# Reordering three pieces of work inside an attention loop: rank matmuls, a q/k copy and a bias addition

## The edit

On ScalarE the copy of the upper half of the next step's first q/k product moves ahead of the fourth head's exponentials; on VectorE its lower half moves ahead of the fourth head's reciprocals. On TensorE the rank matmuls move from behind the transposes of the context to behind the first output product, ahead of the first two heads' transposes; the list of jobs and VectorE's copy of the ranks follow. On GpSimd the output bias is added to the batch's input in step 0 of a batch instead of step 2.

```diff
-        JOBS = ("qa0", "out0", "qb0", "pc", "rk0", "qa1", "out1", "qb1", "px", "qa2", "v1a", "qb2", "v1b", "tf",
+        JOBS = ("qa0", "out0", "rk0", "qb0", "pc", "qa1", "out1", "qb1", "px", "qa2", "v1a", "qb2", "v1b", "tf",
                 "qa3", "v0a", "qb3", "v0b", "lg")
-        LAST = ("qa0", "out0", "qb0", "rk0", "qa1", "out1", "qb1", "qa2", "v1a", "qb2", "v1b", "tf", "lg")
+        LAST = ("qa0", "out0", "rk0", "qb0", "qa1", "out1", "qb1", "qa2", "v1a", "qb2", "v1b", "tf", "lg")
...
                 if gq == 0:
+                    add_b_out(b)
                     if not last:
                         twice_rstd(b + 2)
...
-                if gq == 2:
-                    add_b_out(b)
...
                 exponentials(n, 2)
+                if n + 1 < NQ:
+                    qk_high(n + 1, 0)
                 exponentials(n, 3)
                 if first:
                     split_hi(CO + gq, wo_in if gq == 0 else None)
-                if n + 1 < NQ:
-                    qk_high(n + 1, 0)
...
                 inverse_sums(n, 2)
-                inverse_sums(n, 3)
                 if n + 1 < NQ:
                     qk_low(n + 1, 0)
+                inverse_sums(n, 3)
                 if gq < 2 and not first:
                     residual(b - 1, gq, job(b, f"out{gq}"))
+                if gq == 0 and b >= 2:
+                    ranks(job(b, "rk0"))
...
-                if gq == 0 and b >= 2:
-                    ranks(job(b, "rk0"))
...
                     project_out(job(b, "out0"), 0, 1 - p)
+                if gq == 0 and b >= 2:
+                    pe.wait_ge(m_free, job(b, "rk0") - 1)
+                    rank(b - 2, bank_of(job(b, "rk0"))).then_inc(m_done, 1)
...
-                if gq == 0 and b >= 2:
-                    pe.wait_ge(m_free, job(b, "rk0") - 1)
-                    rank(b - 2, bank_of(job(b, "rk0"))).then_inc(m_done, 1)
```

## What the kernel has to compute

```python
x = x + xattn(layernorm(x), ctx)          # 8 x 256 x 256
x = x + ffn(layernorm(x))

# xattn: xn = layernorm(x) * gamma + beta
q = xn @ w_q;  k, v = split(context @ w_kv)        # 16 heads of 64
attn = softmax(q * SCALE @ k.T)
out = (attn @ v).reshape(B, SQ, INNER) @ w_out + b_out
return out * tanh(gate)

# ffn: top = argmax(x @ Wr + br) ; for each token its expert e
h1 = relu(x @ We1[e] + be1[e]);  oe = h1 @ We2[e] + be2[e]
```

## Baseline

| what | value |
| --- | --- |
| time, median of 3 (lowest to highest) | 587.33 us (587.17 to 587.60) |
| the profiled execution: time, span | 587.47 us, 585.7 us |
| PE busy | 526.2 us (90%) |
| DVE, ACT, POOL busy | 360.2, 302.0, 221.0 us |
| PE busy in 140-192, 192-244, 244-296 and 296-348 us | 50.14 us of 52 in each |
| PE busy in 400-440 us (between attention and experts) | 24.33 us of 40 |
| upper halves of q/k (ACT, L574), 64 of them | 611 ns each |
| lower halves of q/k (DVE, L770), 64 of them | 692 ns each |
| PE share of the chain that ended last | 73% |

### One profiled run, no edit

The page is one execution under the profiler, slowest core; times in us unless marked ns, Lnnn a source line. Parts: engine busy times, 40 slices in busy tenths (PEclk is TensorE's granted clock), DMA queues, the critical chain, the costliest instruction groups (busy, mean ns, idle before and its releaser), DMA issues.

```text
span 585.7 us, 11678 instructions
## 1 busy us (share of the span) xinstructions
PE 526.2 (90%) x4202; PEld 457.0 (78%) x4202; DVE 360.2 (61%) x869; ACT 302.0 (52%) x859; POOL 221.0 (38%) x268
## 2 busy tenths in 40 slices
PE   1698999999999999999999999999725999999995
PEld 1587888889788888878878887887624889999995
DVE  4266566665765675676576567557688555555552
ACT  3477667556666656665665676566851112211121
POOL 1465345332454443355344345424321123222232
PEclk9899999999999999999999999999956899999999
DMA  8600025000000000000000000102971011111100
GB/s 284 191 20 1 2 89 218 1 2 19 1 20 19 1 11 28 2 1 19 20 1 20 1 1 2 46 2 67 365 198 38 19 37 38 40 37 43 41 20 15
DMA packets 19750, 29.00 MB, mean 50 GB/s; under 512 B 2287, under 2 KB 15984, under 8 KB 19568
## 3 DMA queue, kind: packets, MB, share of 16 engines
q1 hardware_dynamic: 12672, 14.09, 8.0%
q10 hardware_dynamic: 5344, 9.96, 4.7%
q0 software_dynamic: 1680, 4.22, 2.0%
HBM read 22.06 MB, written 6.60 MB: 49 GB/s over the span
## 4 chain that ended last, share of the span: by engine, by line
PE 73%; ACT 11%; DVE 10%; DMA 2%; issue 2%; POOL 1%; SPq 0%; POOLq 0%; DVEq 0%; ACTq 0%
PE bank L1086 17%; PE bank L1088 15%; PE bank L1087 15%; PE bank L1139 7%; ACT p_sb L579 7%; PE bank L1152 7%; PE bank L1125 6%; DVE qk_lo_sb L770 3%; PE bank L1304 3%; ACT qk_hi_sb L574 2%; DVE w_lo L938 1%; PE bank L1175 1%; PE bank L1113 1%; DVE neg_max L775 1%; DMA w_lo<-in_w_q 1%
## 5 line engine op out<-in xcount | busy, mean ns | idle before, releaser
L474 POOL TENSOR_TENSOR p_sb<-p_sb,inv_sum 128x512 f32<-128x512 f32 x128 | 130.7, 1042 | 159.4 <-DVE inv_sum L781 159.3
L579 ACT ACTIVATE p_sb<-bank,neg_max 128x256 f32<-128x256 f32 x256 | 117.9, 479 | 37.1 <-DVE neg_max L775 37.1
L587 ACT ACTIVATE pt_sb<-bank 128x512 f32<-128x512 f32 x128 | 70.1, 604 | 72.7 <-PE bank L1139 72.5
L775 DVE TENSOR_REDUCE neg_max<-bank 128x2 f32<-128x512 f32 x128 | 81.3, 679 | 20.3 <-PE bank L1125 20.3
L770 DVE TENSOR_TENSOR qk_lo_sb<-bank,qk_hi_sb 128x512 fp32r<-128x512 f32 x64 | 44.3, 692 | 59.8 <-ACT qk_hi_sb L574 59.8
L677 ACT ACTIVATE h1t_hi<-bank 128x512 fp32r<-128x512 f32 x38 | 20.7, 596 | 104.1 <-PE bank L1304 104.1
L1139 PE MATMUL bank<-ident,p_sb 128*128 128x128 f32 x512 | 67.3, 274 | 1.3 <-DVE o_lo L788 0.5
L1152 PE MATMUL bank<-pt_sb,v_sb 128*64 128x256 f32 x512 | 62.3, 385 | 0.0
L1139 PEld LDWEIGHTS bank<-ident,p_sb 128*128 128x128 f32 x512 | 58.5, 142 | 4.4 <-POOL p_sb L474 1.4
L574 ACT ACTIVATE qk_hi_sb<-bank 128x512 fp32r<-128x512 f32 x64 | 39.1, 611 | 35.3 <-PE bank L1088 35.3
L579 ACT ACTIVATION_READ_ACCUMULATOR p_sb<-bank,neg_max 128x1 f32 x256 | 54.0, 211 | 0.0
(11 more groups left out here) (145 smaller groups left out, 1386.7 us busy)
## 6 DMA issues: line engine op xcount, KB each, us to landing
w_lo<-in_we ACTq DMA_DIRECT2D x4, 1024.0 KB, 8.5
w_lo<-in_we ACTq DMA_DIRECT2D x1, 4096.0 KB, 23.8
xg<-expert_rows SPq DMA_DIRECT2D x19, 129.5 KB, 2.1
c_in<-in_ctx SPq DMA_DIRECT2D x8, 256.0 KB, 2.6
expert_rows<-xn SPq DMA_DIRECT2D x5, 388.5 KB, 8.3
x_all<-in_x SPq DMA_DIRECT2D x1, 1792.0 KB, 11.3
x_all<-in_be ACTq DMA_DIRECT2D x1, 1536.0 KB, 7.9
w_lo<-in_w_q SPq DMA_DIRECT2D x2, 512.0 KB, 6.6
```

The lines of the kernel that those rows point to most:

```text
L474: g.tensor_tensor(pv, pv, rs, ALU.mult).then_inc(norm_done, 1)
L579: last = a.activation(p_sb[:, (h * TB + t) * S:(h * TB + t + 1) * S], s_ps[h][:, t * S:(t + 1) * S], ACT.Exp, bias=neg_max[:, h * TB + t:h ...
L587: a.activation(pt_sb[:, h * TB * S:(h + 1) * TB * S], t_ps[h % 2][:, :], ACT.Copy).then_inc(pt_done, 1)
L775: v.tensor_reduce(neg_max[:, h * TB:(h + 1) * TB], s_ps[h][:, :].rearrange("p (t k) -> p t k", t=TB), AX.X, ALU.max, negate=True).then_inc ...
```

## On the chip

New time over old: 0.9742, so faster.

The changed kernel takes 571.82 us (median of 4 runs, 571.19 to 572.65) against 587.25 us (median of 4, 586.82 to 587.60) for the kernel before. The ratio is 0.9742, 95% interval 0.9716 to 0.9768: 15.4 us faster, where 10.3 us were forecast. The ratios in this document are estimated from the single runs and can differ by some 0.2% from the quotient of two medians. In the profiled executions the span falls from 585.7 to 569.5 us.

The account below looks back on a forecast made before the run. TensorE was taken to bound the kernel from attention's second batch to its end, so only emptying its waits helps: 587.3 - 5.4 - 4.9 = 577.0 us, between 574.5 and 581.0 us 8 times in 10.

Parts of the forecast that it names:

- The direction and the two places: Attention, 40 to 420 us: faster by over 0.2% (chance 0.90); TensorE waits 5.4 us before projections, 4.9 before rank matmuls.
- the 0.9 us forecast: Third step of a batch: upper-half copy ahead of exponentials frees the bank about 0.9 us sooner, covering TensorE's 0.73 us wait.
- The price of a stop: TensorE's two waits in attention: removing them gains the idle time shown, 5.4 us and 4.9 us.
- The output bias: nothing: Output bias addition on GpSimd, 1.30 us: moving it gains nothing, as GpSimd idles in both places.
- No harm to the fourth head, no new wait: Third step's 0.64 us copy costs nothing; first step's second q/k product gets no wait. Rival: exponentials' delay, 596.8 us; slower, 0.04.
- All later work shifts with it: Work after attention: starts from the end of attention and shifts with it; no separate term in the sum.

## Review

### Why the prediction was right in direction and wrong in size

The kernel took 571.82 us instead of 587.25 us, 15.4 us less, where the forecast was 10.3 us less, 577.0 us. The main cause of the gain is that TensorE, which bounds the attention loop, no longer stops for the lower half of a q/k product that frees one of its two shared banks. The loop, from the first attend matmul of its first step to that of its last step but one, takes 353.4 us instead of 368.4 us: 15.0 us, nearly the whole gain. With the rank matmuls moved alone it was 6.5 us shorter; with the q/k copy (both its halves, which were not run apart) and the bias addition moved it was 8.8 us shorter.

Two steps of the forecast failed: that a stop costs the idle time shown, and that the output bias is worth nothing. Steps are measured here from the first attend matmul of the step before to their own.

**The direction and the two places: right.** The forecast named two stops, the rank matmuls in a batch's first step and the second q/k product in its third, and both are gone from the waits. It put the whole 5.4 us down to third steps; of the nine waits six, of 0.74 us, lie in the third steps of batches 1 to 6, one of 0.27 us in that of the last batch, and two of 0.36 us in the first batch's third and fourth steps. With the upper half's copy ahead of the fourth head's exponentials, that copy starts 4.26 us into the third step instead of 5.16, the 0.9 us forecast.

**The price of a stop: the term that was mis-sized.** The forecast took the idle time shown, 4.9 us before the rank matmuls and 5.4 us before q/k products, together 10.3 us. The steps measured gave more: five first steps shrank by 1.25 us each (6.2 us, for 4.9 shown); six third steps by 0.92 us, the last batch's by 0.54 and the first batch's third and fourth by 0.62 us each (7.3 us, for 5.4 shown; part of it needed the bias move, below). Idle time is counted from the modelled end of the matmul before, but the next matmul, when free, starts earlier. In the changed kernel the second product of a third step started 0.86 us after the transposes in front of it, 0.17 us before their record ended; in the kernel before it started 1.77 us after them. The delay is 0.91 us, of which 0.73 us was shown as idle. The rank wait works out the same way: its start was 1.58 us behind that of the context's transposes, 0.43 us when what followed them was free, so the delay was 1.15 us for 0.98 us shown. The ranks also fit 0.11 us better in the new place (0.36 us to the next start instead of 0.47). The transposes in front of the two stops, in the kernel before:

```profile
201.36 1.03 PE L1139 MATMUL bank<-ident,p_sb 128*128 128x128 f32 x8
...
230.38 0.60 PE L1113 MATMUL bank<-ident,c_in 128*128 128x128 f32 x4
```

That the end of a matmul in a trace is an estimate, unlike an end on VectorE or ScalarE, is what the Trainium skill says in "Perfetto Trace Analysis", section "Tensor Engine Instruction (MATMUL, LD_WEIGHTS)"; the 0.17 us by which a free product starts ahead of the end recorded before it agrees.

**Gains left out of the sum.** The first batch's second step shrank by 0.82 us: there VectorE reaches the normalising of the next batch's input sooner, and the wait of TensorE for it fell from 1.6 to 0.8 us. The fourth steps of six batches shrank by 0.11 us each, 0.7 us, with no idle time shown before. With the 6.2 us of the rank stops and the 7.3 us of the q/k stops that makes 15.0 us, the loop's gain.

**"The output bias: nothing": wrong.** The reason given was that GpSimd idles in both places. Moved alone the addition is indeed worth nothing (ratio 0.9992, 0.9970 to 1.0014; loop 368.45 us against 368.42). But with the q/k copy moved alone the third steps shrank only from 12.84 to 12.36 us, and with both to 11.92: the bias move is worth 0.44 us in each, 2.6 us over six batches. The loop gained 6.1 us by the q/k copy alone and 6.5 us by the rank matmuls alone, 12.6 us: of the 4.7 us by which its 15.0 us exceed the 10.3 us forecast, 2.4 us came only with the bias move. The forecast looked at GpSimd's idle time and not at what VectorE does at that moment. Left in the third step, the addition meets VectorE's two standardising operations, which take 2.06 us instead of 1.09; the lower half of the second product comes late, and TensorE stops 0.56 us at the next transposes. In the kernel before, the earlier stop of the same step hid this: the two operations took 1.41 us beside the addition, and the lower half behind them waited another 0.50 us for ScalarE all the same.

```profile
203.23 1.30 POOL L462 TENSOR_TENSOR x_all<-x_all,bo_b 128x512 f32<-128x512 f32 x1
...
203.59 1.41 DVE L712 TENSOR_SCALAR xf<-stage,mv,rstd 128x256 f32<-128x256 f32 x2
...
205.50 0.69 DVE L770 TENSOR_TENSOR qk_lo_sb<-bank,qk_hi_sb 128x512 fp32r<-128x512 f32 x1 [0.50 <-ACT qk_hi_sb L574]
```

That it is the meeting, and not GpSimd's work, was shown by making the q/k and rank moves, leaving the addition in the third step, and holding it there until the standardising is done: 11.91 us a step and 571.26 us, as fast as the whole change.

The Trainium skill, "SBUF — State Buffer", section "Who interferes with whom", says of such a meeting that VectorE in its two-port mode, which a `tensor_scalar` can enter, and GpSimd share a port pair, and that the one that issues second fully blocks. The trace with the q/k copy moved alone agrees in that GpSimd's normalising started ahead of VectorE's pair (198.44, 198.87) and the pair ended 0.15 us behind the end of the addition that followed; whether the block is full it does not show.

**No harm to the fourth head, no new wait: right.** The fourth head's exponentials, behind a copy of 0.63 us, held up nothing: no step of the loop got longer by more than 0.02 us. The second product in the first step starts 0.51 us after the residual has freed its bank (219.95, 220.46).

**"All later work shifts with it": right within the scatter.** Outside the loop the two traces differ by 1.2 us in favour of the change, in stretches that it does not shorten: loading at the start 1.2 us less, the last step 1.1 us more, the work behind attention 1.2 us less (its tiles took 6.62 us each instead of 6.72, told at the end). Over the eight traces of this study the time to the first attend lay between 36.85 and 39.03 us and the work from the last step's first attend matmul to the end of the last GpSimd instruction between 165.05 and 168.41 us, and with the rank matmuls moved alone both were longer than in the kernel before.

### What to carry to other kernels

Price a stop of TensorE from start to start: compare the start of the matmul that waits with the distance at which the same pair follows when free, rather than adding up the idle time shown. When one stop is taken away, look for the wait that stood in its shadow in the same step, and time the change of that one too; here the q/k copy and the bias addition, worth 6.1 and 0.0 us when moved alone, were worth 8.8 us together. Before calling an operation on GpSimd free because GpSimd idles, look at what VectorE runs beside it.

### What the runs showed of the hardware

Two fp32 operations of VectorE from SBUF to SBUF (128x256, scalars from a column) took 0.73 us where GpSimd was idle, 1.09 us where it was normalising, 1.41 us beside part of the bias addition, and 2.06 us where a normalising and the addition followed each other. The delay follows the end of GpSimd's operation: in the kernel before, the first of the two ended 0.14 us behind the addition (254.80, 254.66 us), and with the q/k copy moved alone the second did so by 0.15 us. VectorE's operations that read PSUM kept their time beside GpSimd (0.69 us for a lower half while the bias was added).

The whole change was traced twice. The last of the 32 attention steps has the same matmuls in both traces, yet it took 9.37 us in one and 8.23 us in the other. By the windows view the granted clock of its end was 0.66 in the first, so the stretch lies partly at 1.2 and partly at 2.4 GHz, after two waits of TensorE of 0.54 and 0.52 us:

```profile
397.50:400.53 3.03, 3.03 (x20) 3.01 (x18) 1.32 (x3) 2.91 (x7) 1.85 (x2) 0.66 1.08 386
```

and 1.00 in the second, after waits of the same kind:

```profile
396.60:399.70 3.10, 2.90 (x26) 2.64 (x26) 2.39 (x6) 3.10 (x7) 2.62 (x3) 1.00 1.07 376
```

Once they ran steadily, the expert tiles took 6.72 us each in the traces of the kernel before and of the rank matmuls moved alone, and 6.62 us, but for one tile in two of the traces, in the other six, that of the bias addition moved alone among them, at a granted clock of 1.00: 24 matmuls in a row followed each other at 118 ns in the one and at 114 ns in the other. Over 19 tiles that is at most about 1.9 us. It needs no shorter attention, as the bias addition moved alone shows; whether it goes with the code of a kernel or with the execution was not found.
